# Two layer-norm applications of a four-layer graph network, from VectorE to GpSimd

**Profiler page.** One profiled execution on the slowest core, in us unless ns is written; L12 is line 12 of the kernel. 1 busy time (PEld: TensorE's weight loads), 2 busy tenths in 40 slices (PEclk: granted clock), 3 DMA queues, 4 the chain that ended last, 5 costly groups with the idle time before them and its releaser, 6 DMA issues.

```text
span 970.7 us, 21141 instructions
## 1 busy us (share of the span) xinstructions
PE 932.3 (96%) x6556; PEld 794.5 (82%) x6556; DVE 859.0 (88%) x3554; ACT 812.1 (84%) x2289; POOL 636.0 (66%) x968
## 2 busy tenths in 40 slices
PE   6999999999999999999999999999999999999897
PEld 5887778888888878888888878887888878888786
DVE  4656799999999999999999999999999999988673
ACT  2444578898989899898989899898989899888796
POOL 0124266777677676777677676777677676785654
PEclk9799999999999999999999999999999999999999
DMA  4101010010101010000101010000001010000000
GB/s 113 33 1 33 2 34 3 18 28 19 28 13 34 2 46 2 17 29 19 29 13 33 3 45 2 18 28 19 29 12 35 2 45 2 7 7 8 6 13 11
DMA packets 31853, 20.43 MB, mean 21 GB/s; under 512 B 4346, under 2 KB 31485, under 8 KB 31742
## 3 DMA queue, kind: packets, MB, share of 16 engines
q1 hardware_dynamic: 29310, 17.39, 6.3%
q10 hardware_dynamic: 2432, 1.71, 0.6%
HBM read 14.50 MB, written 4.19 MB: 19 GB/s over the span
## 4 chain that ended last, share of the span: by engine, by line
DVE 48%; PE 33%; issue 10%; ACT 4%; POOL 3%; DMA 0%; SPq 0%; POOLq 0%; DVEq 0%; ACTq 0%
PE ps_e L1343 11%; PE ps_l L1343 10%; DVE S L1155 9%; DVE S L1167 8%; DVE hid L1085 4%; PE ps_o L1574 4%; DVE st_e L922 4%; DVE xn_e L933 3%; PE ps_t L1559 3%; DVE mix L972 2%; DVE h_e L933 2%; DVE mv_e L927 2%; DVE y_e L1034 1%; DVE nm L1165 1%; PE ps_l L1511 1%
## 5 line engine op out<-in xcount | busy, mean ns | idle before, releaser
L466 POOL TENSOR_SCALAR S<-S,rc 128x256 f32<-128x256 f32 x512 | 308.2, 619 | 0.0
L1574 PEld LDWEIGHTS ps_o<-G,ET 128*128 128x128 f32 x2048 | 250.3, 192 | 21.0 <-issue 13.4
L1574 PE MATMUL ps_o<-G,ET 128*128 128x128 f32 x2048 | 262.8, 275 | 0.7 <-ACT ET L675 0.5
L665 ACT ACTIVATE S<-S,nm 128x256 f32<-128x256 f32 x512 | 254.1, 500 | 2.0 <-DVE S L1167 1.9
L1155 DVE CUSTOM_DVE_ANT_0 S<-ps_s,M 128x256 f32<-128x256 f32 x512 | 185.8, 417 | 0.2 <-issue 0.2
L675 ACT ACTIVATE ET<-ps_t 128x512 f32<-128x512 f32 x256 | 149.6, 586 | 21.3 <-PE ps_o L1574 11.6
L1167 DVE SCALAR_TENSOR_TENSOR S<-S 128x1024 f32<-128x1024 f32 x128 | 161.9, 1266 | 0.0
L1559 PE MATMUL ps_t<-ident,S 128*128 128x128 f32 x1024 | 148.8, 273 | 4.4 <-ACT ET L675 3.7
L463 POOL TENSOR_TENSOR fence_pool<-fence_pool 128x1 f32<-128x1 f32 x128 | 40.7, 318 | 166.5 <-DVE rc L1172 165.2
L1559 PEld LDWEIGHTS ps_t<-ident,S 128*128 128x128 f32 x1024 | 119.9, 141 | 31.5 <-issue 25.6
L445 POOL TENSOR_TENSOR hid<-hid,sq 128x512 f32<-128x512 f32 x64 | 88.3, 1410 | 29.6 <-ACT sq L635 29.6
(11 more groups left out here) (173 smaller groups left out, 1950.7 us busy)
## 6 DMA issues: line engine op xcount, KB each, us to landing
A<-in_adj_dram SPq DMA_DIRECT2D x16, 512.0 KB, 4.0
x_in<-in_x_dram SPq DMA_DIRECT2D x16, 256.0 KB, 2.8
out_dram<-res SPq DMA_DIRECT2D x32, 128.0 KB, 1.8
key_rows<-qk_cols SPq DMA_DIRECT2D x48, 8.0 KB
hid<-in_L_gnn_fc_w_dram ACTq DMA_DIRECT2D x1, 512.0 KB, 6.2
sq<-in_L_gnn_fp_w_dram ACTq DMA_DIRECT2D x1, 512.0 KB, 7.4
w_sb<-in_L_gnn_W_dram ACTq DMA_DIRECT2D x2, 256.0 KB, 8.3
xn_l<-in_L_gnn_W_self_dram ACTq DMA_DIRECT2D x1, 64.0 KB, 2.5
```

Source lines behind the costliest of these rows:

```text
L466: last = pool.tensor_scalar(row, row, rc[u % SB][:, k:k + 1], 1.0, ALU.mult, ALU.mult)
L665: ins = act.activation(row, row, ACT.Exp, bias=nm[u % SB][:, k:k + 1], scale=-1.0, accum_out=sm[u % SB][:, k:k + 1])
L1574: last = pe.matmul(ps_o[:, (HALVES * g + i) * D:(HALVES * g + i + 1) * D], ET[j][:, m, i * P:(i + 1) * P], G[q][:, HALVES * g + m, h, :], ...
```

**Timings so far.**

- time, median of 3: 973.0 us (972.39 to 973.01)
- the profiled execution: 972.47 us, its span 970.7 us
- busy share of the span: TensorE 96%, VectorE 88%, ScalarE 84%, GpSimd 66%
- busy from 400 to 456 us: TensorE 55.00, VectorE 53.87, ScalarE 51.22, GpSimd 40.21 us
- chain that ended last: VectorE 48%, TensorE 33%, issue 10%, ScalarE 4%, GpSimd 3%
- granted TensorE clock, mean: 0.990

**Computes.**

```
h = relu(layernorm(x));  x = x + L0(h, adj)   # gated: gate * hop + (1 - gate) * x W_h, then elu
h = relu(layernorm(x));  x = x + L1(h, adj)   # layernorm again, then gamma, beta; Laplacian hop; softplus
h = relu(layernorm(x));  x = x + L2(h, adj)   # neighbour sum, 512 wide, RMS norm, silu
h = relu(layernorm(x));  x = x + L3(h, adj)   # 8 attention heads, projection, sigmoid
# layernorm(x) = (x - mean) / sqrt(var + 1e-5), by row of 128
```

**Patch.** Two of the five applications, the one inside L1 (`normed1`) and the one ahead of L3 (`h3`), are issued by GpSimd with the same operations and signals. In GpSimd's list `h3` stands between `normalise(t - 3, 4)` and `normalise(t - 3, 5)`, and `normed1` behind `final_out(t - 3, 1)`, ahead of the four `silu_block` steps. `h3` also waits on GpSimd for the step that read its tile last. All other steps keep their engines and their order.

```diff
@@ GpSimd
+            def apply(t, k, dst, src, mv, rs, s_rs, sig):
+                pool.wait_ge(s_rs.semaphore, s_rs.at(t, k))
+                for r in range(R):
+                    last = pool.tensor_scalar(dst[:, r, :], src[:, r, :], mv[:, r, 0:1], rs[:, r:r + 1],
+                                              ALU.subtract, ALU.mult)
+                last.then_inc(sig.semaphore, 1)
+
+            def normed1(t):
+                apply(t, 3, xn_e, h1_e, mv_e, rs_e, e_rs, e_xn)
+
+            def h3(t, q):
+                if due(l_zh.at(t - 1)):
+                    pool.wait_ge(l_zh.semaphore, l_zh.at(t - 1))
+                apply(t, 2, xn_l, XH[q], mv_l, rs_l, l_rs, l_xn)
+
                 if tail:
                     normalise(t - 3, 4)
+                if heads:
+                    h3(t - 2, p)
+                if tail:
                     normalise(t - 3, 5)
...
                 if tail:
                     final_out(t - 3, 1, 1 - p)
+                if early:
+                    normed1(t)
                 if late:
                     silu_block(t - 1, 0)
@@ VectorE
-            def normed1(t):
-                apply(t, 3, xn_e, h1_e, mv_e, rs_e, e_rs, e_xn)
-
...
-            def h3(t, q):
-                apply(t, 2, xn_l, XH[q], mv_l, rs_l, l_rs, l_xn)
-
...
-                if heads:
-                    h3(t - 2, p)
...
-                if early:
-                    normed1(t)
```

**Predicted.** VectorE was taken to bound the kernel. A delay of 4.1 to 5.0 us per pair, less 0 to 1.1 us back, over about 13.5 passes gave 40 to 68 us more: 1026 us, range 1003 to 1048.

**Outcome.** The edit cost 24.0% of the run time.

With the change the kernel takes 1205.53 us (1204.7 to 1207.99, 4 runs) against 972.69 us before: a ratio of 1.2398, 95% interval 1.2376 to 1.2419, so 232.8 us slower. The profiled execution took 1204.71 us; its span is 1202.7 us, against 970.7 us before, and the mean granted TensorE clock fell from 0.990 to 0.903. A pass in the middle takes 69.12 us (502.13 to 571.25, from one start of normed1 to the next) instead of 55.4 us.

The account below looks back on a forecast made before the run.

Parts of the forecast that it names:

- VectorE sets the pace and TensorE waits for it at the norms, so lateness is lost time: Steady part: VectorE is busy 53.87 of the 56 us from 400 to 456, and TensorE waits for it at layer norms.
- When GpSimd reaches the norm inside L1: GpSimd starts normed1 at 411.7 to 412.3, behind a normalisation and the output addition; VectorE ran it at 407.20.
- What the norm takes on GpSimd: The four operations of normed1 on GpSimd take half the normalisation's length, about 1.4 us.
- The transposes behind the wait: TensorE's transposes of normed1 take 0.65 us; VectorE then goes on at 413.9 to 414.8 instead of 409.81.
- The norm ahead of L3: GpSimd starts h3 behind another normalisation, about when VectorE would have run it; between nothing and 1.1 us back per pair.
- The passes: Net loss of 3.0 to 5.0 us in each of about 13.5 passes with attention work: 40 to 68 us.
- The way to the other side: GpSimd reaches both norms before anyone needs them; VectorE keeps 2.2 us in each of 16 pairs: 938 us; faster 0.03.

**Why the prediction had the direction right and the size wrong.**

**The outcome and its cause.** The kernel became 232.8 us slower, 1205.5 us against 1026 us predicted (1003 to 1048). The main cause is that GpSimd, which works off one fixed list, comes to the norm inside L1 7.1 us and to the norm ahead of L3 4.4 us after their statistics are ready (VectorE had begun them 2.4 and 0.35 us after), and then takes 3.12 us for four operations that took VectorE 1.11 us. VectorE and TensorE work off fixed lists too and stand still meanwhile: a pass in the middle grew from 55.4 to 69.12 us, by 13.7 us, where 3.0 to 5.0 us were forecast. Of VectorE's 261.2 us of added idle time, 206.7 us stand ahead of the two reads that follow the moved norms (100.4 and 106.3 us). Put earlier in GpSimd's list, with the same operations, the two norms cost 134 us less (1071.6 us), so the place is the largest part that a run shows. TensorE's clock, which falls while it waits, is 58 us (1147.1 us with the waits filled by spare matmuls), and the dearness of the operation at least 32 us more (1114.7 us with one scalar operand, at full clock). These parts overlap and do not add up to the whole: the earlier places shorten the clock's loss too. A kernel with the earlier places, the cheaper operation and the held clock together was not run, so how much of the loss these three leave is open.

**VectorE sets the pace and TensorE waits for it at the norms, so lateness is lost time.** Right. Of VectorE's 261.2 us of added idle time 258.9 us stand at four reads, and no other wait of VectorE fell by more than 1.7 us to make up for it. VectorE's own operations did not slow down beside a busier GpSimd (its two largest groups took 418 and 1269 ns an operation, 417 and 1266 ns before).

**When GpSimd reaches the norm inside L1.** Right. The prediction had it start 3.1 to 3.7 us after the reciprocal that releases the normalisation ahead of it; it started 3.36 us after it. It also held that GpSimd may be quicker while VectorE stands still: that normalisation took 1.84 us, against 2.87 us before.

**What the norm takes on GpSimd.** Wrong. The prediction put four 128x128 operations at half the length of four 128x256 normalisations, 1.4 us; they took 3.12 us, 795 ns each. A normalisation reads one per-partition scalar and multiplies; the norm subtracts one and multiplies by another. With the multiplication alone an operation took 366 ns, near the 0.35 us that the prediction counted; with the subtraction alone 719 ns. The size of the tile was scaled, but the form was another. Scaling by size is not exact either: half of the 1.84 us that the normalisation took beside a waiting VectorE would be 0.23 us an operation. Apart from this, the prediction's start, operations and transposes add up to 413.75 to 414.35 us, and it wrote 413.9 to 414.8 without naming the rest.

**The transposes behind the wait.** Wrong: 0.65 us was taken, as in the kernel before, but TensorE came out of the 6.80 us wait at a granted clock of 0.50, and they took 1.11 us. What ran next was slow too. This term was missing altogether, and it is the 58 us. The Trainium skill, page "TensorE: Matmul & The Clock Gate", Part 1, says that the array's clock is at half or at full rate, depending on how busy the array has been. The trace agrees, with 0.50 behind the wait and 1.00 in the busy stretch from 516 to 525 us.

**The norm ahead of L3.** Wrong, and the larger miss of the two. The prediction took GpSimd to reach it about when VectorE had run it and counted a gain between nothing and 1.1 us per pass. GpSimd's list has the residual of the pass before and a normalisation in between, and that residual waits for a softplus step (it writes `pre`) that VectorE does just behind the norm's old place. With the change GpSimd began the norm 4.4 us after its statistics, and VectorE waited 7.23 us at its read in that pass instead of gaining. In the trace before, GpSimd's timeline already showed it:

```profile
429.81 1.27 POOL L422 TENSOR_TENSOR X<-pre,softp 128x512 f32<-128x512 f32 x1 [3.14 <-DVE pre L1051]
...
431.23 1.84 POOL L466 TENSOR_SCALAR S<-S,rc 128x256 f32<-128x256 f32 x4
```

GpSimd was through with these at 433.07, and VectorE had begun the norm at 428.02. Moved alone, this norm made the kernel 144.9 us slower (1116.7 us against 971.8 us), and VectorE waited 109.9 us for it. The prediction named only the normalisation next to it in the list. That step's reciprocal was done at 425.21, but the step began only at 431.23, behind the residual.

**The passes.** The prediction counted 13.5 passes with the attention work. That was nearly so for the full wait: the norm inside L1, moved alone, made VectorE wait some 6.9 us in 13 passes. But it waited in all 16, 99.6 us in all: 2.2, 2.2 and 6.2 us in the first three, where GpSimd's list is short and the price of the operation is paid all the same.

**The way to the other side**, 938 us with GpSimd ahead of both norms, would need GpSimd to finish before anyone needs the result. Even with both put earlier, the norm ahead of L3 right behind its statistics, VectorE waited 28.4 us for the norm inside L1 and 54.4 us for the one ahead of L3.

**What to carry to other kernels.**

Before a step moves to an engine with slack, walk that engine's whole list back from the new place, to the last wait that the step would now inherit; an idle share of 34% says nothing of when the engine is free. Price the step by the same operation with the same operands, not by a similar one scaled by size. Where TensorE is made to wait, add what it does slowly afterwards: that cost did not go by the length of the wait here.

**What the runs showed of the hardware.**

- GpSimd's `tensor_scalar` on 128x128 f32 took 795 ns with a subtracted and a multiplied per-partition scalar, 719 ns with the subtraction and a constant, 366 ns with the multiplication and a constant; VectorE took 342 ns for the first. Whether the subtraction or its operand, a strided column of the statistics, makes the difference was not tried. The Trainium skill, page "GPSIMD Engine Reference", Engine selection, has work with one tensor input at roughly line rate on GpSimd and with two at about half VectorE's speed. The 366 ns, near VectorE's 342 ns, agree with that; the 795 ns, 2.3 times VectorE's with one tensor input, do not, and here the measurement decides.
- How long TensorE's clock stayed low did not go by the length of the wait ahead of it. Behind 5.50 us of waiting, with the change as it is, the granted clock was back at 1.00 some 3 us after the transposes began; behind 5.47 us, with only the norm ahead of L3 on GpSimd, and behind 3.76 us, with the cheaper operation, it took some 10 us. What decides between the two was not tried. So with the cheaper operation 28.7 us less waiting of VectorE for the norm ahead of L3 brought no time (1209.0 us against 1205.5 us) until spare matmuls held the clock (1114.7 us against 1147.1 us).
- With both norms earlier in GpSimd's list, where VectorE is at work for part of the time that it had stood still, the operations of the norm ahead of L3 grew from 795 to 925 ns on average. Whether VectorE's work does that was not tried.
